# Rotary attention: first-pass score tiles issued in twos on opposite row halves

## Chip, cores and metric

One core of a Trainium2 chip runs the whole kernel. The metric is device time in microseconds, the median of the runs. "TensorE", "VectorE", "ScalarE", "GpSimd" and "SyncE" are the core's engines (PE, DVE, ACT, POOL and SP in the rows).

## Reference

The kernel computes one block over x of shape (4, 1024, 128): a rotary attention, a gated feed-forward layer, an attention with a relative position bias, and the feed-forward layer again, each on the layer norm of x and added to x. The change touches only the rotary attention:

```python
# H = 16 heads, D = 8, scale = D ** -0.5; B, T, C = 4, 1024, 128
qkv = (x @ Wqkv).reshape(B, T, 3, H, D).transpose(2, 0, 3, 1, 4)
q, k, v = qkv[0], qkv[1], qkv[2]
q, k = _apply_rope(q, cos, sin), _apply_rope(k, cos, sin)
att = jnp.einsum('bhqd,bhkd->bhqk', q, k) * scale
att = jnp.where(causal[None, None], att, -jnp.inf)
att = jax.nn.softmax(att, axis=-1)
out = jnp.einsum('bhqk,bhkd->bhqd', att, v)
```

## The kernel before

The 64 (batch, head) pairs are worked off in 16 units of 4 heads (`UNITS`, `G4`). Each q and k is kept as three bf16 parts, stacked so that one head fills 51 rows of a 64-row half of the partitions: heads 0 and 2 of a unit lie on the lower row half, heads 1 and 3 on the upper one (`q_side`, `k_side`). A score matmul therefore uses 64 rows of the array.

**First pass.** Softmax needs each query's row maximum. `scores1` (TensorE, L762 to L774) computes scores with queries on the partitions, and `banks` (VectorE, L704 to L711) reduces them. Work is cut into tiles of one PSUM bank, 128 queries by 512 keys or a mixture of narrower pieces. `FIRST_PASS` has 9 kinds for each head: 2 masked ones, `DIAGONALS`, each with four diagonal blocks of 128 by 128 (one 128-row matmul writes the causal mask into the bank, L769, four 64-row matmuls add to it, L771); 3 mixed ones (128 + 384 or 256 + 256 keys, two matmuls and two reductions); and 4 whole ones (one matmul, one reduction). With 4 heads that is `TILES` = 36 tiles a unit. Tile n is kind n // 4 of head n % 4, so the 8 masked tiles are the first 8. The tiles go round a ring of three banks (`RING`, banks 3 to 5): tile n waits (L767) until tile n - 3 is reduced (`p1_max`).

**Second pass.** A unit has 12 steps, `SECOND_PASS`. In each, `scores2` (L789 to L794) computes one key tile's scores against up to 512 queries for the 4 heads, keys on the partitions. ScalarE takes exponentials (L673), GpSimd zeroes what lies above the diagonal (L595), and `weighted` (L796 to L811, here called W) multiplies them by the values, fp32, the four heads in four column groups. Steps 0 to 3 belong to queries 0 to 511 and are 512, 384, 256 and 128 wide; steps 4 to 8 are 512 wide, steps 9 to 11 384, 256 and 128. The scores of the second pass have a ring of four banks (`RING_2`), which the output's transposes (`o_transposed`, L817, after steps 1 and 5) and the transposed maxima (L823, after step 8) pass through as well.

**How the passes interleave.** TensorE works in program order. `IN_A_STEP` gives it within a step: scores of head 0, a place, head 1, a place, head 2, a place, head 3, a place, and the weighted product of the step before. `interleave` deals the 36 first-pass tiles of a later unit out to the 48 places in proportion to each step's width. Steps 7 to 11 of unit u hold the first tiles of unit u + 2 (`LATER` = 7), steps 0 to 6 the remaining tiles of unit u + 1. Before step 0 of unit 0 there is a start in which unit 0's 36 tiles and unit 1's early ones run by themselves. VectorE follows the same list of places. At step 7 it joins the maxima (`join_max`), at steps 3 and 7 it takes a reciprocal.

Of the kernel before, what the change touches and what calls it, by code (L numbers as in the profile page):

```python
# [20 lines left out]
P = 128  # L21
# [19 lines left out]
G4 = 4  # L41
# [404 lines left out]
DIAGONALS = [([(qt, qt, 1, qt % TPC) for qt in range(lo, lo + TPC)], [(0, TPC, 1, 0, lo)]) for lo in (0, TPC)]  # L446
# [4 lines left out]
FIRST_PASS = DIAGONALS + BEFORE  # L451
# [4 lines left out]
STEPS = len(SECOND_PASS)  # L456
DIAG_STEPS = [s for s, (qc, kt, _) in enumerate(SECOND_PASS) if kt >= qc * TPC]
TILES = G4 * len(FIRST_PASS)
RING = 3
RING_2 = 4  # L460
assert TILES % RING == 0


IN_A_STEP = (0, "place", 1, "place", 2, "place", 3, "place", "product")
SLOTS_1 = IN_A_STEP.count("place")


# [4 lines left out]
def interleave():  # L472

    weight = [CH - off + P for _, _, off in SECOND_PASS for _ in range(SLOTS_1)]
    order = list(range(LATER * SLOTS_1, STEPS * SLOTS_1)) + list(range(LATER * SLOTS_1))
    out, at, seen = [None] * len(weight), 0, 0
    for place in order:
        seen += weight[place]  # L480
        upto = -(-TILES * seen // sum(weight))
        out[place] = (at, upto)
        at = upto
    return out


PLACES = interleave()
EARLY = PLACES[-1][1]

# [21 lines left out]
def rope_attention(nc, g, block, f):  # L511
# [4 lines left out]
    with ExitStack() as c:  # L516
# [7 lines left out]
        p1_done, p1_max = sem("p1_done"), sem("p1_max")  # L524
# [9 lines left out]
        psS = [bank(7), bank(0), bank(1), bank(2)]  # L534
        ps1 = [bank(RING + n) for n in range(RING)]
        psO = bank(6)
# [4 lines left out]
        def q_side(i, h):  # L541
            return stack[i][(h % 2) * HALF:(h % 2 + 1) * HALF, 0, h // 2, :]

        def k_side(i, h):
            return stack[i][(h % 2) * HALF:(h % 2 + 1) * HALF, 1, h // 2, :]

        @block.sync
        def _(sp):
            sp.wait_ge(g.lrow_stored, 16)
            sp.wait_ge(g.later_loaded, 48)  # L550

            def max_rows(u, i):
                sp.wait_ge(m_row, u + 1)
                for p in range(2):
                    rows = slice(p * HALF + ROW_M, p * HALF + ROW_M + 3)
                    sp.dma_start(stack[i][rows, 0, :, :], mrow[p * 6 * NQ:(p + 1) * 6 * NQ, :]).then_inc(m_loaded, 16)

            def bias_rows(h):

                sp.dma_start(g.lrep[ds(h, 1), :, :], g.lsmall[ds(h, 1), :].unsqueeze(1).broadcast_to([1, P, LROW])).then_inc(g.lrow_stored, 16)  # L560

            def half(u, i):
                max_rows(u + 1, (i + 1) % 3)
                if not (isinstance(u, int) and u + 3 >= UNITS):
                    sp.wait_ge(s2_done, G4 * STEPS * (u + 1))
                    load_stack(sp, g, u + 3, i)
                bias_rows(u)

            max_rows(0, 0)
            half(0, 0)  # L570
            with sp.Fori(0, (UNITS - 4) // 3) as v:
                for k in range(3):
                    half(v * 3 + (k + 1), (k + 1) % 3)
            half(UNITS - 3, (UNITS - 3) % 3)
            half(UNITS - 2, (UNITS - 2) % 3)
            bias_rows(HEADS - 1)


            sp.wait_ge(v_unit, UNITS)
            sp.wait_ge(o_norm, 2 * HEADS // G4)  # L580
            front_sync(sp, g, f, False)
            sp.wait_ge(g.lrow_stored, 16 * (HEADS + 1))
            for i in range(3):
                sp.wait_ge(st_loaded[i], LOADS * 16 * len([u for u in range(UNITS) if u % 3 == i]))
# [117 lines left out]
        @block.vector  # L702
        def _(dve):
            def banks(u, lo, hi):  # L704
                for n in range(lo, hi):
                    h, (_, reductions) = n % G4, FIRST_PASS[n // G4]
                    dve.wait_ge(p1_done, u * TILES + (n + 1))
                    for col, tiles, w, kind, qt in reductions:
                        src = ps1[n % RING][:, col * P:(col + tiles * w) * P].rearrange("p (t k) -> p t k", t=tiles)
                        ins = dve.reduce_max(mx[:, kind, (h % 2) * 2 + h // 2, qt:qt + tiles], src, AX.X)  # L710
                    ins.then_inc(p1_max, 1)  # L711

            def join_max(u):
                dve.wait_ge(p1_max, TILES * (u + 1))
                if u > 0:
                    dve.wait_ge(mmax3, u)
                dve.reduce_max(m_all[:, :], mx[:, :, :, :].rearrange("p k h q -> p (h q) k"), AX.X).then_inc(joined, 1)
                dve.wait_ge(joined, u + 1)

            def reciprocal(n):  # L720
                dve.wait_ge(o_in, n + 1)
                dve.reciprocal(rden[:, :, :], o_raw[:, :, :, HD_A]).then_inc(o_rden, 1)

            def half(u, first, ahead=True, after=True):
                for s in range(STEPS):
                    if ahead and s == LATER:
                        join_max(u + 1)
                    for slot in range(SLOTS_1):
                        if ahead if s < LATER else after:
                            banks(u + 1 if s < LATER else u + 2, *PLACES[s * SLOTS_1 + slot])  # L730
                        if slot == 0:
                            if s == 3 and not first:
                                reciprocal(u * 2 - 1)
                            if s == TPC + 3:
                                reciprocal(u * 2)
                    if not ahead and s == 5:
                        front_vector_stream(dve, g, f, False)
                    if not ahead and s == 8:
                        front_vector_normal(dve, f)

            dve.memset(mx[:, :, :, :], LOW).then_inc(mx_set, 1)
            dve.wait_ge(mx_set, 1)
            dve.wait_ge(g.ffn_in_place, 3)
            dve.memset(psO, 0.0).then_inc(o_cleared, 1)
            banks(0, 0, TILES)
            join_max(0)
            banks(1, 0, EARLY)
            half(0, True)
            for u in range(1, UNITS - 3):
                half(u, False)  # L750
            half(UNITS - 3, False)
            half(UNITS - 2, False, True, False)
            half(UNITS - 1, False, False, False)
            reciprocal(2 * UNITS - 1)

        @block.tensor
        def _(pe):
# [2 lines left out]
                pe.wait_ge(st_loaded[i], n * (LOADS * 16))  # L760

            def scores1(u, i, lo, hi):  # L762
                for n in range(lo, hi):
                    h, (products, _) = n % G4, FIRST_PASS[n // G4]
                    diagonal = n // G4 < len(DIAGONALS)
                    if not (isinstance(u, int) and u == 0 and n < RING):
                        pe.wait_ge(p1_max, u * TILES + (n + 1 - RING))  # L767
                    if diagonal:
                        pe.matmul(ps1[n % RING], g.identb[:, :], g.maskq[:, :], start=True, stop=False)  # L769
                    for qt, k0, w, col in products:  # L770
                        ins = pe.matmul(ps1[n % RING][:, col * P:(col + w) * P], q_side(i, h)[:, qt * P:(qt + 1) * P],  # L771
                                        k_side(i, h)[:, k0 * P:(k0 + w) * P], start=not diagonal,
                                        stop=not diagonal or qt == products[-1][0])
                    ins.then_inc(p1_done, 1)  # L774

            def ring_free(kind, n):

# [47 lines left out]
            def half(u, i, first, ahead=True, after=True, filled=0):  # L825
                pe.wait_ge(m_loaded, 32 * (u + 1))
                for s in range(STEPS):
                    place = 0
                    for what in IN_A_STEP:
                        if isinstance(what, int):  # L830
# [120 lines left out]
def front_vector_stream(dve, g, f, second):  # L951

    dve.wait_ge(f.att_T if second else f.added_mm, 1)
    dve.wait_ge(f.xb_ready, 1)
    dve.tensor_tensor(f.xc[0][:, :, :], f.tiles(f.psA), f.xb[:, :, :], ALU.add).then_inc(f.xc_ready, 1)
    dve.wait_ge(f.xc_ready, 1)
    for t in range(TPC):
        ins = dve.bn_stats(f.stat[:, t, :], f.xc[0][:, t, :])
    ins.then_inc(f.stats_done, 1)
    wait_alone(dve, f.stats_done, 1, g.seen_dve)  # L960
    for t in range(TPC):
        ins = dve.bn_aggr(f.mv[:, t, :], f.stat[:, t, :])
    ins.then_inc(f.aggr_done, 1)
    dve.wait_ge(f.aggr_done, 1)
    dve.tensor_scalar_add(f.ve[:, :], f.mv[:, :, 1], EPS).then_inc(f.var_ready, 1)
# [844 lines left out]
```

## Time and profile before

| | |
|---|---|
| runs | 1881.56 us median of 3 (1877.53 to 1884.18) |
| profiled execution | 1880.88 us, span 1879.1 us |
| TensorE busy, mean granted clock | 1793.7 us (95%), 0.979 |
| VectorE busy | 1328.2 us (71%) |
| ScalarE busy | 1154.0 us (61%) |
| GpSimd busy | 614.0 us (33%) |

The rotary attention takes some 450 us of the span, the attention with bias most of what comes after 600 us. A matmul's busy time lasts from its start to its modelled end and includes a wait in the pipeline, so that overlapping matmuls are counted once and a high share alone does not show a bound. A granted clock of 1.00 is 2.4 GHz and 0.50 is 1.2 GHz.

### The profile page before, as it was taken

How to read it: one execution, taken by the hardware profiler on the slowest of the kernel's cores; microseconds unless marked ns; L12 is line 12 of the kernel's file. 1: busy time of each engine (PE TensorE's matmuls, PEld its weight loads, DVE VectorE, ACT ScalarE, POOL GpSimd, SP SyncE). 2: the span in 40 equal slices, each digit the busy share in tenths (PEclk: the TensorE clock that was granted, in tenths of full speed). 3: DMA queues.
4: the chain of work that ended last, by engine and by line, in shares of the span. 5: the costliest groups of instructions: out<-in, count | busy, mean ns of one | idle time of the engine just before them, and what ended most of it. 6: DMA issues, size and time to landing. Idle time of an engine off the chain costs nothing. (4 is left out here: it accounts for less than half of the span.)

```text
span 1879.1 us, 41474 instructions
## 1 busy us (share of the span) xinstructions
PE 1793.7 (95%) x13817; PEld 1002.2 (53%) x13817; DVE 1328.2 (71%) x4097; ACT 1154.0 (61%) x2671; POOL 614.0 (33%) x955
## 2 busy tenths in 40 slices
PE   6799999999988889999999999999999999999998
PEld 3323333333334456666666666666666666666643
DVE  6778888888827766666676676676676766666754
ACT  5438778778873356666666666566666666666522
POOL 6613223322332233333333333333333333333311
PEclk9769999999999999999999999999999999999999
DMA  4501111111101110010110100100100100100011
GB/s 123 155 1 45 32 38 45 39 31 45 28 27 45 51 43 24 27 41 23 34 33 23 38 30 23 38 30 23 38 29 23 40 27 23 45 23 23 30 40 40
DMA packets 61864, 71.17 MB, mean 38 GB/s; under 512 B 8098, under 2 KB 50882, under 8 KB 61734
## 3 DMA queue, kind: packets, MB, share of 16 engines
q1 hardware_dynamic: 61318, 68.49, 11.8%
q10 hardware_dynamic: 416, 1.25, 0.2%
q8 instruction: 45, 0.74, 0.2%
q14 instruction: 85, 0.70, 0.1%
HBM read 36.84 MB, written 11.56 MB: 26 GB/s over the span
## 5 line engine op out<-in xcount | busy, mean ns | idle before, releaser
L1461 POOL TENSOR_SCALAR room<-room,b_rden 128x768 f32<-128x768 f32 (+7 forms) x512 | 376.5, 748 | 745.6 <-DVE b_rden L1549 742.2
L1541 DVE CUSTOM_DVE_ANT_0 room<-ps,band 128x768 f32<-128x768 f32 (+7 forms) x512 | 386.9, 756 | 184.4 <-PE ps L1651 132.3
L1493 ACT ACTIVATE room<-room,b_neg_max 128x768 f32<-128x768 f32 (+7 forms) x512 | 398.6, 779 | 65.8 <-DVE b_neg_max L1545 60.9
L710 DVE TENSOR_REDUCE row_max<-ps 128x1 f32<-128x512 f32 (+4 forms) x768 | 369.6, 548 | 66.1 <-PE ps L771 64.3
L1504 ACT COPY probsT<-ps 128x512 f32<-128x512 f32 (+3 forms) x384 | 203.9, 531 | 277.8 <-PE ps L1662 277.6
L1662 PEld LDWEIGHTS ps<-identf,room 128*128 128x128 f32 x2304 | 262.4, 141 | 197.7 <-issue 118.8
L673 ACT ACTIVATE probs<-ps 128x512 f32<-128x512 f32 (+3 forms) x768 | 324.5, 507 | 63.2 <-PE ps L793 54.8
L1662 PE MATMUL ps<-identf,room 128*128 128x128 f32 x2304 | 351.1, 279 | 2.1 <-ACT probsT L1504 2.0
L1651 PE MATMUL ps<-pair_qk 64*128 64x512 f32 (+3 forms) x1536 | 318.9, 520 | 4.6 <-DVE b_max L1541 4.4
L771 PE MATMUL ps<-stack 64*128 64x128 bf16 (+3 forms) x1152 | 204.4, 287 | 8.2 <-DVE row_max L710 7.1
L1559 DVE COPY probsT<-ps 128x512 f32<-128x512 f32 (+3 forms) x384 | 188.2, 490 | 17.9 <-PE ps L1662 16.8
L1651 PEld LDWEIGHTS ps<-pair_qk 64*128 64x128 f32 x1536 | 127.2, 186 | 112.3 <-issue 93.1
L793 PE MATMUL ps<-stack 64*128 64x512 bf16 (+3 forms) x768 | 183.5, 331 | 1.5 <-ACT probs L673 0.6
L809 PE MATMUL ps<-probs,v_unit 128*9 128x512 f32 (+3 forms) x1536 | 160.9, 491 | 7.3 <-POOL probs L595 5.3
L595 POOL TENSOR_SCALAR_AFFINE_SELECT probs<-probs 128x256 f32<-128x256 f32 x256 | 103.1, 408 | 196.6 <-ACT probs L673 191.4
L1675 PE MATMUL ps<-probsT,room 128*64 128x128 f32 x2304 | 154.9, 279 | 0.0
L1675 PE MATMUL ps<-probsT,pair_v 128*64 128x128 f32 x2304 | 154.0, 278 | 0.0
L1566 DVE COPY room<-ps 128x128 f32<-128x128 f32 x256 | 73.4, 287 | 102.1 <-PE ps L1675 102.0
L1627 PE MATMUL ps<-x_normT,w_pair 128*128 (+1 forms) x256 | 137.6, 621 | 0.0
L1675 PEld LDWEIGHTS ps<-probsT,room 128*64 128x64 f32 x2304 | 123.9, 137 | 25.6 <-issue 23.8
L1675 PEld LDWEIGHTS ps<-probsT,pair_v 128*64 128x64 f32 x2304 | 123.1, 136 | 25.7 <-issue 23.3
L771 PEld LDWEIGHTS ps<-stack 64*128 64x128 bf16 x1152 | 74.9, 96 | 102.8 <-DVE row_max L710 66.7
(175 smaller groups left out, 1725.0 us busy)
## 6 DMA issues: line engine op xcount, KB each, us to landing
batch_xT<-x_normT SPq DMA_DIRECT2D x33, 512.0 KB, 2.9
band<-bias_rows_dram SPq DMA_DIRECT2D x64, 128.0 KB, 2.1
stack<-qk_parts_dram SPq DMA_DIRECT2D x64, 96.0 KB
qk_parts_dram<-room SPq DMA_DIRECT2D x6, 768.0 KB, 4.9
stack<-qk_parts_dram SPq DMA_DIRECT2D x64, 64.0 KB
bias_rows_dram<-bias_rows_once_dram SPq DMA_DIRECT2D x16, 192.0 KB, 3.6
w_pair<-L_attn_b_Wq SPq DMA_DIRECT2D x33, 64.0 KB, 1.9
w_pair<-L_attn_b_Wk SPq DMA_DIRECT2D x33, 64.0 KB, 2.0
```

What stands on the lines that cost most here:

```text
L673: act.activation(pt[s % 3][:, h, off:CH], ring("scores", u * (G4 * STEPS) + G4 * s + h)[:, off:CH], ACT.Exp, scale=float(HD_A) ** -0.5).th ...
L710: ins = dve.reduce_max(mx[:, kind, (h % 2) * 2 + h // 2, qt:qt + tiles], src, AX.X)
L771: ins = pe.matmul(ps1[n % RING][:, col * P:(col + w) * P], q_side(i, h)[:, qt * P:(qt + 1) * P], k_side(i, h)[:, k0 * P:(k0 + w) * P], sta ...
L793: pe.matmul(ring("scores", n)[:, off:CH], k_side(i, h)[:, kt * P:(kt + 1) * P], q_side(i, h)[:, qc * CH + off:(qc + 1) * CH], start=True, ...
L1461: pool.tensor_scalar(p, p, rden[:, t % SLOTS, h:h + 1], 1.0, ALU.mult, ALU.mult).then_inc(norm_done, 1)
L1493: act.activation(p, p, ACT.Exp, bias=mneg[:, t % SLOTS, h:h + 1], scale=1.0 / HD_B, accum_out=den[:, t % SLOTS, h:h + 1]).then_inc(exp_don ...
L1504: act.copy(pT[t % 2][:, h, q * GROUP:q * GROUP + nb, :].rearrange("p n q -> p (n q)"), psT[(g0 + q) % 2][:, 0:nb * P]).then_inc(t_out[mine ...
L1541: dve.tensor_tensor_reduce(out=sc[:, slot, h, 0:w], in0=psS[h][:, 0:w], in1=band[par][:, h, T - w:T], scale=1.0, scalar=LOW, op0=ALU.add, ...
L1559: dve.tensor_copy(pT[t % 2][:, h, q * GROUP:q * GROUP + nb, :].rearrange("p n q -> p (n q)"), psT[(g0 + q) % 2][:, 0:nb * P]).then_inc(t_o ...
L1651: ins = pe.matmul(psS[h][:, lo:hi], qk[par][rows, 0, qt * P:(qt + 1) * P], qk[par][rows, 1, lo:hi], start=True, stop=True)
L1662: ins = pe.transpose(psT[n % 2][:, (b % GROUP) * P:(b % GROUP + 1) * P], sc[:, t % SLOTS, h, b * P:(b + 1) * P], g.identf[:, :])
L1675: ins = pe.matmul(psO[h * HD_B:(h + 1) * HD_B, at:at + P], v[par][:, b, h * HD_B:(h + 1) * HD_B], pT[t % 2][:, h, b, :], start=b == 0, sto ...
```

## The change

The first pass no longer goes kind by kind over four heads. `ORDER_1` lists tiles in twos: the same kind for heads 0 and 1, or for heads 2 and 3. One head of a pair lies on the lower row half, the other on the upper one. The four masked pairs are each followed by 3 or 4 of the 14 plain pairs. `scores1` takes the two tiles of a pair together: it waits for both banks, writes both masks where there are any, and then issues each product for one tile and at once for the other. The ring still has three banks. Each step has two places instead of four, and each place gets an even number of tiles. The second pass issues heads 0 and 1 next to each other, and heads 2 and 3. The number of matmuls, masks and reductions stays the same.

```diff
+def first_pass_order():
+
+    masked = [(f, x) for f in range(len(DIAGONALS)) for x in range(2)]
+    plain = [(f, x) for f in range(len(DIAGONALS), len(FIRST_PASS)) for x in range(2)]
+    pairs = []
+    for n, pair in enumerate(masked):
+        pairs += [pair] + plain[n * len(plain) // len(masked):(n + 1) * len(plain) // len(masked)]
+    return [(f, 2 * x + k) for f, x in pairs for k in range(2)]
+
+
+ORDER_1 = first_pass_order()
...
-IN_A_STEP = (0, "place", 1, "place", 2, "place", 3, "place", "product")
+IN_A_STEP = (0, 1, "place", 2, 3, "place", "product")
...
-        upto = -(-TILES * seen // sum(weight))
+        upto = 2 * -(-TILES // 2 * seen // sum(weight))
...
-                    h, (_, reductions) = n % G4, FIRST_PASS[n // G4]
+                    f, h = ORDER_1[n]
+                    reductions = FIRST_PASS[f][1]
...
-                for n in range(lo, hi):
-                    h, (products, _) = n % G4, FIRST_PASS[n // G4]
-                    diagonal = n // G4 < len(DIAGONALS)
-                    if not (isinstance(u, int) and u == 0 and n < RING):
-                        pe.wait_ge(p1_max, u * TILES + (n + 1 - RING))
-                    if diagonal:
-                        pe.matmul(ps1[n % RING], g.identb[:, :], g.maskq[:, :], start=True, stop=False)
+                for n in range(lo, hi, 2):
+                    f = ORDER_1[n][0]
+                    products, diagonal = FIRST_PASS[f][0], f < len(DIAGONALS)
+                    for k in range(2):
+                        if not (u == 0 and n + k < RING):
+                            pe.wait_ge(p1_max, u * TILES + (n + k + 1 - RING))
+                        if diagonal:
+                            pe.matmul(ps1[(n + k) % RING], g.identb[:, :], g.maskq[:, :], start=True, stop=False)
                     for qt, k0, w, col in products:
-                        ins = pe.matmul(ps1[n % RING][:, col * P:(col + w) * P], q_side(i, h)[:, qt * P:(qt + 1) * P],
-                                        k_side(i, h)[:, k0 * P:(k0 + w) * P], start=not diagonal,
-                                        stop=not diagonal or qt == products[-1][0])
-                    ins.then_inc(p1_done, 1)
+                        for k in range(2):
+                            h = ORDER_1[n + k][1]
+                            ins = pe.matmul(ps1[(n + k) % RING][:, col * P:(col + w) * P], q_side(i, h)[:, qt * P:(qt + 1) * P],
+                                            k_side(i, h)[:, k0 * P:(k0 + w) * P], start=not diagonal,
+                                            stop=not diagonal or qt == products[-1][0])
+                            if qt == products[-1][0]:
+                                ins.then_inc(p1_done, 1)
```

## Rows read from the trace of the kernel before

**Rows 1.** The page's head and its busy times.

```profile
span 1879.1 us, 41474 instructions
...
PE 1793.7 (95%) x13817; PEld 1002.2 (53%) x13817; DVE 1328.2 (71%) x4097; ACT 1154.0 (61%) x2671; POOL 614.0 (33%) x955
```

**Rows 2.** Windows: the start, one unit, its steps 0-6, its steps 7-11.

```profile
core 0: us, PE busy (x) PEld busy (x) DVE busy (x) ACT busy (x) POOL busy (x), PEclk, DMA share, GB/s
77.58:104.43 26.85, 24.73 (x80) 6.65 (x80) 22.97 (x48) 0.54 (x2) 2.97 (x2) 0.50 0.26 79
...
367.24:394.61 27.37, 26.62 (x237) 8.78 (x235) 23.50 (x52) 22.10 (x55) 8.11 (x23) 1.00 0.14 40
367.24:382.07 14.83, 14.35 (x122) 4.30 (x119) 13.64 (x30) 12.89 (x33) 4.14 (x11) 1.00 0.25 70
382.07:394.61 12.54, 12.27 (x119) 4.48 (x117) 9.86 (x23) 9.21 (x24) 3.96 (x12) 1.00 0.02 4
```

**Rows 3.** Waits in that unit: total us, times, longest us.

```profile
DVE row_max L710 <- PE ps L771: 3.7, 5, 1.2
```

**Rows 4.** Timeline, steps 1 and 4 to 6: start us, us, engine, line [idle before].

```profile
369.89 0.41 POOL L595 TENSOR_SCALAR_AFFINE_SELECT probs<-probs 128x256 f32<-128x256 f32 x1 [0.57 <-ACT probs L673]
...
376.31 1.28 DVE L710 TENSOR_REDUCE row_max<-ps 128x1 f32<-128x512 f32 x2
...
376.51 0.39 PE L793 MATMUL ps<-stack 64*128 64x512 bf16 x1
...
376.74 0.38 PE L793 MATMUL ps<-stack 64*128 64x512 bf16 x1
...
377.46 2.12 ACT L673 ACTIVATE probs<-ps 128x512 f32<-128x512 f32 x4
...
377.65 0.39 PE L771 MATMUL ps<-stack 64*128 64x512 bf16 x1
...
378.24 0.39 PE L771 MATMUL ps<-stack 64*128 64x512 bf16 x1
...
378.56 1.05 PE L809 MATMUL ps<-probs,v_unit 128*9 128x512 f32 x8
...
379.54 0.66 PE L817 MATMUL ps<-identf,oT 128*128 128x128 f32 x4
...
380.12 0.39 PE L793 MATMUL ps<-stack 64*128 64x512 bf16 x1
380.13 0.39 PE L771 MATMUL ps<-stack 64*128 64x512 bf16 x1
...
380.58 0.69 DVE L710 TENSOR_REDUCE row_max<-ps 128x1 f32<-128x512 f32 x1 [0.60 <-PE ps L771]
```

**Rows 5.** Timeline of the start: masked tiles, then a full VectorE.

```profile
80.80 0.61 PE L769 MATMUL ps<-mask_query_key,identb 128*128 128x512 bf16 x1
81.34 0.61 PE L771 MATMUL ps<-stack 64*128 64x128 bf16 x4
81.88 0.61 PE L769 MATMUL ps<-mask_query_key,identb 128*128 128x512 bf16 x1
...
86.31 12.83 DVE L710 TENSOR_REDUCE row_max<-ps 128x4 f32<-128x512 f32 x32 [0.39 <-PE ps L771]
```

**Rows 6.** Timeline: weighted products of 384, 256 and 128 columns.

```profile
372.81 0.83 PE L809 MATMUL ps<-probs,v_unit 128*9 128x384 f32 x8
...
374.10 0.62 PE L809 MATMUL ps<-probs,v_unit 128*9 128x256 f32 x8
...
376.17 0.41 PE L809 MATMUL ps<-probs,v_unit 128*9 128x128 f32 x8
```

**Rows 7.** Timeline, step 8: a masked tile, and when VectorE reads it.

```profile
386.29 0.39 PE L769 MATMUL ps<-mask_query_key,identb 128*128 128x512 bf16 x1
386.61 0.23 PE L771 MATMUL ps<-stack 64*128 64x128 bf16 x1
...
387.05 2.65 DVE L710 TENSOR_REDUCE row_max<-ps 128x4 f32<-128x512 f32 x4 [1.25 <-PE ps L771]
```

## The prediction

> **What bounds the kernel now.** I read the page first: TensorE shows 1793.7 us of work in a span of 1879.1 us [rows 1]. That does not make TensorE the bound, because a matmul that waited inside its pipeline still counts. So next came the windows of one unit. A unit of the rotary attention, counted from the first second-pass matmul of its step 0 to that of the next unit, takes 27.37 us: 14.83 us for steps 0 to 6 and 12.54 us for steps 7 to 11 [rows 2]. VectorE, which reduces the first-pass tiles, is busy for 23.50 us of it, ScalarE for 22.10 us. In steps 0 to 6 VectorE is nearly full (13.64 of 14.83 us), in steps 7 to 11 it is not (9.86 of 12.54 us) [rows 2]. The waits put a number on that: VectorE lacked a first-pass tile for 3.7 us of this unit, in 5 waits [rows 3].
>
> Then the timeline, for what each handover takes. A 512-column first- or second-pass matmul hands TensorE to the next after 0.22 us (376.51 to 376.74), and two on opposite row halves start together (380.12 and 380.13) [rows 4]. The first-pass matmul of 380.13 is read by VectorE from 380.58, 0.45 to 0.46 us later. Two reductions that end at 377.59 (376.31 and 1.28 long) are spaced 0.60 us, each is 0.68 long, and the matmul they free starts at 377.65: a bank comes free 0.74 us after its reduction began [rows 4]. A tile reduced in two parts takes 0.66 us: the 32 reductions of 12.83 us [rows 5] are 12 such tiles and 8 whole ones, (12.83 - 0.08 - 8 x 0.60) / 12; its bank is free about 0.80 us after it began. A change between the 64-row and the 128-row shape costs 0.10 us: 378.24 to 378.56 is 0.32, not 0.22 [rows 4]. The weighted product W then keeps TensorE for 0.98 us at 512 columns (378.56 to 379.54), 0.07 less than its shown 1.05; so its 0.83, 0.62 and 0.41 for narrower steps count 0.76, 0.55 and 0.34 [rows 6]. The output's transposes take 0.58 us (379.54 to 380.12). Exponentials of 512 columns follow each other at 0.49 us (four in 2.12) [rows 4].
>
> **The change.** Three parts belong together. First, the two matmuls of a head pair now share the array. That removes up to 0.22 us of TensorE for each pair: worth something only where TensorE sets the pace. Second, masked tiles leave steps 7 and 8, which hold eight of them now; one costs 0.32 us of mask (386.29 to 386.61) and another 0.33 for products and the way back [rows 7], so such a step takes 4 x 0.65 + 0.32 + 0.98 = 3.9 us. Third, which is the cost: a pair needs two of three banks. A single tile n waits for the reduction of n-3, and VectorE still has two tiles in hand. A pair n, n+1 waits for n-2, and VectorE has one, 0.60 us. From the start of reduction n-2: bank free at 0.74, tile readable 0.46 later, 1.20 us, exactly two reductions of 0.60. There is no slack left; whatever else TensorE does at that moment is VectorE idle time.
>
> For a masked pair it is worse. Both masks precede the products: second mask 0.22, change of shape 0.10, four rounds of products started over 0.17, last one 0.22 long, handover 0.04 to 0.07. A reduction starts about 0.75 us after the second mask, as now after a single mask (386.29 to 387.05) [rows 7], but with only one tile in hand instead of two.
>
> **The walk.** I carry these prices through the twelve steps in TensorE's order: scores 0 and 1, pair, scores 2 and 3, pair, W of the step before. The changed code deals out 2, 4, 2, 2, 4, 4, 2, 4, 4, 4, 2, 2 tiles to steps 0 to 11; masked pairs come first in steps 7, 9, 1 and 4. Before, they were 3, 3, 3, 1, 4, 4, 3, 4, 4, 3, 2, 2. Zero is the first score of step 0, with the last tile's reduction begun at 0.17.
>
> Step 0: pair at 0.31, W (128 wide) 0.85 to 1.19. Step 1: score 1 waits for the exponential that frees its bank, 1.55; masks at 1.81 and 2.03, reductions from 2.78; the second pair must wait for that bank, 3.52, W 3.84 to 4.82, transposes to 5.41. Step 2: pair 5.52 (VectorE was dry from 5.18 to 5.98), W to 6.77. Step 3: pair 7.03, and W waits for GpSimd's zeroing (0.41 us, [rows 4], behind the exponential and two handovers): 7.54 to 8.09. Step 4: masks 8.41 and 8.63, reductions from 9.38, second pair 10.12, W to 10.78. Step 5: pairs at 11.32 and 12.52, W 12.84 to 13.82, transposes to 14.41. Step 6: pair 14.63, W to 16.15. So steps 0 to 6 take 16.15 us against 14.83.
>
> Step 7: masks 16.47 and 16.69, reductions from 17.44, second pair 18.18, W to 19.48. Step 8: pairs 19.70 and 20.96, W to 22.26, the transpose of the maxima 0.19 (an estimate: a 128-column matmul and both changes) to 22.45. Step 9: masks 22.71 and 22.93, reductions from 23.68, second pair 24.42, W to 25.72. Step 10: pair 25.94, W to 27.03. Step 11: pair 27.34, W waits for the zeroing, 27.85 to 28.40. Steps 7 to 11: 12.25 us against 12.54. The unit comes to 28.40 us against 27.37. Of the two old masked steps much is won back (6.3 us where they took some 8), and it is spent again: on masked pairs in steps 1, 4 and 9, each some 0.65 us, and on VectorE running dry behind W and the transposes. VectorE's own work does not change: it idles 1.0 us more per unit.
>
> Fifteen units run steps 0 to 6 with first-pass tiles and fourteen run steps 7 to 11 so: 15 x 1.32 - 14 x 0.29 = +15.7 us.
>
> **The start.** The first 36 tiles run with nothing beside them, at a granted clock of 0.50 (1.2 GHz), in 26.85 us [rows 2]. Mask to products is 0.54 us there, the four products 0.61 [rows 5]. A plain matmul there takes some 0.61 us, an estimate from those products, so a plain pair cycles in 0.74 + 0.61 + 0.07 = 1.42 us instead of 1.20, eight times: +1.7. A split pair cycles in about 1.48 instead of 1.33, six times: +0.9. A masked pair takes 0.74 + 0.54 + 0.61 + 0.07 = 1.96 instead of 2 x 1.08 (80.80 to 81.88 is one tile [rows 5]), four times: -0.8. The next unit's early tiles were 8 masked and 7 plain ones (8 x 1.08 + 7 x 0.66 = 13.3 us) and become 4 and 12 (2 x 1.96 + 6 x 1.48 = 12.8): -0.5. Together +1.3 us.
>
> The sum is +17.0 us. The profiled execution took 1880.88 us, 1.8 more than its span, so it would take 1897.9; the median of the runs is 1881.56, which gives 1898.5 us.
>
> **Unknown prices.** Two things have no row. One is the pair of tiles whose matmuls increment the same semaphore in turn: at best nothing, at most a handover of 0.06 us (377.59 to 377.65) [rows 4]; I take nothing, since the first tile decides. With 0.06 in all 18 pairs the sum grows by 16 us. The other is a masked pair's eight small products sharing the array: at best 0.22 us in all; if they don't share, 0.44. Four masked pairs x 0.22 x 14 is 12 us more. Below: a masked pair whose first mask starts before its partner's bank is free could save up to 0.22, again 12 us.
>
> The Trainium skill (TensorE: Matmul & The Clock Gate, The cost: per-tile semaphore tail) says that increments by matmuls that end together serialize, about 26 ns each. No row here has such a pair; with it on every pair, 0.026 x 18 x 14.5 would add some 7 us.
>
> **Rivals.** *Faster, 0.17.* TensorE's saving decides: masked pairs hide behind other tiles. For it: steps 7 and 8 are TensorE's now and VectorE idles 2.7 us of those five steps. Against it: the bank count above. If the masked pairs cost VectorE nothing, the two masked steps come down from 8.0 to about 6.2 us and nothing is paid elsewhere: -1.8 x 14 = -25, 1856 us. It decides from the point where a pair costs 0.065 us less than in my walk (17 / 14.5 / 18). The Trainium skill (TensorEngine Tiling, Theoretical Speedup) gives up to 2x for contractions of 64 rows or fewer; its PSUM Bottleneck paragraph says that the evacuation gains nothing from it.
>
> *No change, 0.08.* Masked pairs cost half of my 0.65 us: 4 x 0.33 = 1.3 us per unit off, which leaves 1880 to 1884 us.
>
> *Much slower, 0.04.* The opposite halves don't overlap in this order. About 0.22 us on scores and pair ahead of each W, some 0.4 in ten steps: 4 us per unit, 1955 us. Rows at 380.12 and 380.13 speak against it.
>
> *Forecast, 0.71*: lockstep of pairs and banks, own range 1886 to 1913. What a measurement of this kernel can tell from no change is about 0.3%, 5.6 us. Faster by more: 0.17. Within: 0.08. Slower: 0.75. The range takes the forecast's bounds and part of the cases below: 1870 to 1913.
>
> **What would show it.** Units of about 28.4 us; VectorE's wait for first-pass matmuls up from 3.7 to near 5 us per unit, longest behind masks and transposes; its busy time unchanged at 23.5; steps 7 and 8 near 6.3 us instead of 8, steps 1 and 4 longer; paired matmuls 0.00 to 0.01 us apart. I am wrong if VectorE's idle per unit falls, or if plain pairs follow each other on VectorE with gaps of over 0.06 us even where TensorE was free.

## The result

The changed kernel takes 1911.02 us (median of 4 runs, 1907.63 to 1914.92) against 1881.8 us before (4 runs, 1877.53 to 1884.18): a ratio of 1.0165, 95% interval 1.0148 to 1.0182. It is slower by 29 us; 17 were forecast. Of the four runs, the two with a mean granted clock of 0.976, the profiled one among them, take some 6 us more than the two at 0.979.

### The profile page after: what moved, and what is told of

The parts are those of the page before. It is cut to its first block and busy times, and to the rows that moved or that the text cites. A ratio compares the mean times of both kernels' runs of the same rounds, so it can differ in the third digit from the quotient of the medians.

```text
span 1911.9 us, 41651 instructions
## 1 busy us (share of the span) xinstructions
PE 1745.0 (91%) x13771; PEld 980.8 (51%) x13817; DVE 1336.9 (70%) x4097; ACT 1148.2 (60%) x2671; POOL 611.6 (32%) x955
## 5 line engine op out<-in xcount | busy, mean ns | idle before, releaser
L724 DVE TENSOR_REDUCE row_max<-ps 128x1 f32<-128x512 f32 (+4 forms) x768 | 377.2, 550 | 89.9 <-PE ps L788 84.1
L686 ACT ACTIVATE probs<-ps 128x512 f32<-128x512 f32 (+3 forms) x768 | 317.0, 508 | 78.4 <-PE ps L811 75.0
L788 PE MATMUL ps<-stack 64*128 64x128 bf16 (+3 forms) x1152 | 119.6, 285 | 81.3 <-DVE row_max L724 81.3
L811 PE MATMUL ps<-stack 64*128 64x512 bf16 (+3 forms) x768 | 134.7, 333 | 2.5 <-ACT probs L686 0.6
L788 PEld LDWEIGHTS ps<-stack 64*128 64x128 bf16 x1152 | 46.3, 96 | 155.2 <-DVE row_max L724 125.4
```

What stands on the lines that cost most here:

```text
L686: act.activation(pt[s % 3][:, h, off:CH], ring("scores", u * (G4 * STEPS) + G4 * s + h)[:, off:CH], ACT.Exp, scale=float(HD_A) ** -0.5).th ...
L788: ins = pe.matmul(ps1[(n + k) % RING][:, col * P:(col + w) * P], q_side(i, h)[:, qt * P:(qt + 1) * P], k_side(i, h)[:, k0 * P:(k0 + w) * P ...
```

## The profile after

The page's head and busy times of the changed kernel, to be read against [rows 1]:

```profile
span 1911.9 us, 41651 instructions
...
PE 1745.0 (91%) x13771; PEld 980.8 (51%) x13817; DVE 1336.9 (70%) x4097; ACT 1148.2 (60%) x2671; POOL 611.6 (32%) x955
```

TensorE's busy time fell by 49 us and the span grew by 33. The windows show where, in the order of [rows 2]: the start, one unit (from the first second-pass matmul of step 0), its steps 0 to 6, its steps 7 to 11, and last a stretch that has no counterpart before.

```profile
77.51:106.95 29.44, 14.30 (x78) 4.14 (x80) 23.97 (x48) 0.58 (x2) 3.02 (x2) 0.50 0.23 73
...
388.18:417.28 29.10, 24.05 (x236) 7.56 (x235) 24.02 (x52) 21.71 (x54) 8.07 (x23) 1.00 0.13 37
388.18:404.66 16.48, 13.82 (x132) 4.50 (x130) 13.41 (x24) 12.62 (x31) 3.81 (x10) 1.00 0.21 63
404.66:417.28 12.62, 10.23 (x110) 3.06 (x107) 10.61 (x29) 9.09 (x24) 4.25 (x13) 1.00 0.02 4
...
311.20:314.20 3.00, 3.00 (x15) 0.93 (x16) 1.29 (x2) 0.42 (x2) 0.00 (x0) 0.50 0.02 5
```

A unit takes 29.10 us instead of 27.37. Nearly all of it is in steps 0 to 6 (16.48 against 14.83 us); steps 7 to 11, which lost half of their masked tiles, are no faster (12.62 against 12.54 us). Pairing did what it says to TensorE, whose busy time per unit fell from 26.62 to 24.05 us. VectorE's work stayed (24.02 against 23.50 us), with 1.2 us more idle. The Trainium skill (TensorEngine Tiling, PSUM Bottleneck) says that tiling speeds up TensorE but not the evacuation of PSUM, here VectorE's reductions; these rows agree.

The waits of that unit, against [rows 3], with those of TensorE's weight loads (PEld) beside them, first after, then before:

```profile
PEld ps L788 <- DVE row_max L724: 6.8, 8, 1.1
DVE row_max L724 <- PE ps L788: 4.7, 6, 0.9
```

```profile
PEld ps L771 <- DVE row_max L710: 3.2, 7, 0.7
```

Each waits for the other, VectorE for a tile (4.7 us, 3.7 before) and TensorE for a bank (6.8 us, 3.2 before). The timeline of step 1 shows one round of it (first TensorE, then VectorE): the second mask (the record of the first is missing), eight small products, the plain pair, W, and the reduction that follows the products.

```profile
390.23 0.38 PE L784 MATMUL ps<-mask_query_key,identb 128*128 128x512 bf16 x1 [0.16 <-DVE row_max L724]
390.55 0.40 PE L788 MATMUL ps<-stack 64*128 64x128 bf16 x8
...
391.82 0.39 PE L788 MATMUL ps<-stack 64*128 64x512 bf16 x2 [0.71 <-DVE row_max L724]
392.14 1.05 PE L827 MATMUL ps<-probs,v_unit 128*9 128x512 f32 x8
...
390.98 0.69 DVE L724 TENSOR_REDUCE row_max<-ps 128x4 f32<-128x512 f32 x1 [0.79 <-PE ps L788]
```

VectorE sat dry for 0.79 us until 390.98, 0.75 us after the second mask (390.23), as [rows 7] had it for a single mask. Its reduction ended at 391.67. The plain pair started at 391.82: 0.15 us later, where a single tile needed 0.06 (377.59 to 377.65 in [rows 4]). The two matmuls of the pair run as one: x2 in 0.39 us.

One thing more is new. In step 5 of units 6, 7 and 10 TensorE ran at a granted clock of 0.50 for some 3 us (the last window above). In unit 6:

```profile
311.16 1.89 PE L827 MATMUL ps<-probs,v_unit 128*9 128x512 f32 x8
312.99 1.11 PE L835 MATMUL ps<-identf,oT 128*128 128x128 f32 x4
```

W and the transposes took 1.89 and 1.11 us where they take 1.05 and 0.66 [rows 4]; those three units are 30.6 us long, 1.5 more than their neighbours. Together 4.6 us of this profile's 33.

## The experiments

All are compared with the kernel before, run beside them. "Unit" is the time from the first exponential of unit 9 to that of unit 10; before it is 27.36 us.

**one_wait.** A plain pair waits once: the second bank's count implies the first's.

```diff
-                        if not (u == 0 and n + k < RING):
+                        if (k == 1 or diagonal) and not (u == 0 and n + k < RING):
```

> The changed kernel, but a plain pair waits once, for its second bank, which implies the first. Theory 1 (a pair takes two of three banks, so VectorE has one tile in hand): that remains, and only the second waiting instruction goes, about 0.09 us on those pairs that VectorE's release holds up (P L788 starts 0.15 us after the reduction ends, 0.06 before). That is some 0.7 us per unit, 10 us in all: near 1901 us, still 1% slower than before. Rival A (the second wait is the whole loss): 1882 us or less. Rival B (the extra 0.09 us lies in sharing the array, not in the wait): no change, 1911 us.

1900.86 us (1899.21 to 1901.62), 1.0107 of before, interval 1.0090 to 1.0124. Its unit and step 1:

```profile
378.98:407.51 28.53, 23.85 (x232) 7.27 (x233) 23.69 (x52) 21.71 (x54) 8.06 (x22) 1.00 0.13 37
```

```profile
382.11 0.39 PE L788 MATMUL ps<-stack 64*128 64x512 bf16 x2 [0.62 <-DVE row_max L724]
...
381.36 1.89 DVE L724 TENSOR_REDUCE row_max<-ps 128x4 f32<-128x512 f32 x3 [0.87 <-PE ps L788]
```

The reduction of 381.36 is 0.69 us long and ends at 382.05, and the pair starts at 382.11: the handover is 0.06 us again, and three reductions take 1.89 us, which leaves no gap between them. The unit is 0.56 us shorter than the changed kernel's 29.09, and no unit of this profile had the slow clock. Theory 1's number, 1901 us, was met; the second wait is 10 us of the loss, and the larger part stays. The 0.56 us lie in the six steps that hold two pairs (1, 4, 5, 7, 8 and 9), some 0.09 us in each.

**twos_unpaired.** Order, places and heads as changed, but each tile waits for its own bank and is issued whole.

```diff
-                for n in range(lo, hi, 2):
-                    f = ORDER_1[n][0]
+                for n in range(lo, hi):
+                    f, h = ORDER_1[n]
...
-                            pe.wait_ge(p1_max, u * TILES + (n + k + 1 - RING))
+                        pe.wait_ge(p1_max, u * TILES + (n + 1 - RING))
...
```

> The changed kernel's order, places and heads in twos, but each tile waits for its own bank alone (n - 3) and is issued complete before the next. Theory 1 (pairing the banks costs the time): VectorE keeps two tiles in hand, its waits fall from about 6 us per unit to 3 or less, and the kernel comes to 1865 to 1885 us. Rival C (places of two and heads in twos are the loss, not the banks): stays at 1900 or above. The 1.2 GHz stretch in step 5 of some units should go with VectorE's idle time.

1884.08 us (10 runs, 1881.27 to 1884.71), 1.0018, interval 1.0009 to 1.0028.

```profile
366.86:394.56 27.70, 25.74 (x231) 8.73 (x233) 23.84 (x52) 21.71 (x55) 8.05 (x22) 1.00 0.14 38
```

Unpairing gives back 17 us more: 0.83 us per unit, and 4.2 us in the start (the first exponential of unit 0 comes at 116.3 us, in one_wait at 120.4). TensorE is busier by 1.9 us in the unit, and the unit is shorter. The number is Theory 1's (pairing costs the time), and rival C as the whole cause falls. Which part of pairing costs it, this run does not tell: it gives back the bank claimed early and the second mask ahead of the products at once. VectorE's wait in the unit is 3.8 us, a little above the 3 that I expected.

**spread_singles.** The kernel before with the new list of tiles alone: single tiles, four places a step.

```diff
...
-                    h, (products, _) = n % G4, FIRST_PASS[n // G4]
-                    diagonal = n // G4 < len(DIAGONALS)
+                    f, h = ORDER_1[n]
+                    products, diagonal = FIRST_PASS[f][0], f < len(DIAGONALS)
...
```

> The kernel before with one part of the change alone: masked tiles spread among plain ones (same list of tiles), each tile single, four places a step, heads one by one. Theory 1 (spreading is good in itself and paid for only because pairs leave VectorE one tile): steps 7 and 8 fall from 3.9 and 4.0 us to about 3, units from 27.4 to about 26.4, 1860 to 1872 us, faster than before. Rival D (a masked tile outside steps 7 and 8 costs VectorE as much as it saves there): 1882 us or more.

1873.96 us (1873.38 to 1874.80), 0.9963, interval 0.9951 to 0.9976, 2 us above the stated range. Unit 27.01 us:

```profile
362.01:389.02 27.01, 25.46 (x231) 8.52 (x233) 23.90 (x52) 22.08 (x54) 8.06 (x22) 1.00 0.14 39
```

Spreading helps single tiles, by 0.35 us per unit, a third of what I expected. Steps 7 and 8, counted between their first exponentials, fall from 3.90 and 4.04 us to 3.19 and 2.89, but steps 9 and 4 grow from 1.79 and 2.39 to 2.81 and 2.90. The rest of the 7 us is in the start, where unit 0's first exponential comes at 116.7 us instead of 119.7.

**heads_in_twos.** The kernel before with heads in twos and two places in a row.

```diff
-IN_A_STEP = (0, "place", 1, "place", 2, "place", 3, "place", "product")
+IN_A_STEP = (0, 1, "place", "place", 2, 3, "place", "place", "product")
```

> The kernel before with another part alone: heads 0 and 1, and 2 and 3, next to each other, with two places in a row behind each pair; tiles single and in the old order. Theory 1: within 0.5% of before, 1873 to 1891 us. Rival C (heads in twos hold TensorE up for ScalarE): 1895 us or more.

1889.17 us (1888.68 to 1892.20), 1.0051, interval 1.0033 to 1.0070. Unit 28.00 us:

```profile
373.07:401.07 28.00, 26.72 (x236) 9.01 (x234) 23.70 (x52) 21.61 (x55) 8.07 (x23) 1.00 0.14 39
```

This is inside the stated band, but it is no zero: bunching costs 8 us by itself. Nearly the same step, from spread_singles to twos_unpaired (which also deals tiles out in even numbers), costs 0.69 us per unit. Heads in twos and places in twos were not tried apart.

**masked_one_by_one.** one_wait, with masked tiles issued singly and plain ones in pairs.

```diff
+                    if diagonal:
+                        for m in (n, n + 1):
+                            h = ORDER_1[m][1]
+                            if not (u == 0 and m < RING):
+                                pe.wait_ge(p1_max, u * TILES + (m + 1 - RING))
+                            pe.matmul(ps1[m % RING], g.identb[:, :], g.maskq[:, :], start=True, stop=False)
...
+                        continue
```

> one_wait (unit 28.53 us, 1901 us), with the masked tiles issued singly, each on its own bank, and plain tiles still in pairs. Theory 1 as my walk has it: the masked pairs carry most of what pairing costs, since two masks and a change of shape stand before the first readable tile; of the 0.83 us per unit between one_wait (28.53) and twos_unpaired (27.70) at least 0.6 comes back, unit 27.7 to 27.95 us, 1885 to 1893 us. Rival E (plain pairs carry it, because a bank is claimed a tile early at every W): unit 28.3 us or more, 1897 us or more.

1884.97 us (10 runs, 1882.53 to 1887.79), 1.0022, interval 1.0012 to 1.0032, at the lower end of the stated range.

```profile
368.02:395.73 27.71, 24.88 (x231) 8.46 (x233) 23.84 (x52) 21.71 (x54) 8.11 (x22) 1.00 0.14 38
```

And VectorE's waits there, for masked tiles (L787) and for plain ones (L799):

```profile
DVE row_max L724 <- PE ps L787: 2.4, 4, 0.7
...
DVE row_max L724 <- PE ps L799: 1.4, 2, 0.8
```

The unit is that of twos_unpaired to 0.01 us. So in this order the four masked pairs carry the whole 0.83 us, 0.2 us each, and 8 of a unit's 36 tiles decide over pairing; plain pairs with one wait neither cost nor give anything in a unit. Rival E falls. In the start, at half clock, it is otherwise: unit 0's first exponential comes at 118.1 us here, 1.8 after twos_unpaired (plain pairs) and 2.3 before one_wait (masked pairs).

What a masked pair pays for can be read in step 9, first in one_wait, then in twos_unpaired:

```profile
401.37 0.61 PE L784 MATMUL ps<-mask_query_key,identb 128*128 128x512 bf16 x2
402.34 0.69 DVE L724 TENSOR_REDUCE row_max<-ps 128x4 f32<-128x512 f32 x1 [0.79 <-PE ps L788]
```

```profile
388.63 0.39 PE L783 MATMUL ps<-mask_query_key,identb 128*128 128x512 bf16 x1
389.39 0.69 DVE L724 TENSOR_REDUCE row_max<-ps 128x4 f32<-128x512 f32 x1 [0.57 <-PE ps L785]
```

From the first mask to VectorE it takes 0.97 us with two masks and 0.76 with one, and VectorE's idle time before it differs by 0.22 us, the distance from one such matmul to the next. Neither mask waited for a bank. In both kernels the first one follows the score ahead of it by 0.26 us, and in one_wait the reduction that frees the second mask's bank had ended well before that mask started: 0.72, 0.55, 0.95 and 0.71 us in steps 1, 4, 7 and 9. So the price of a masked pair is the second mask ahead of the first product, and not the bank that it claims early.

**pairs_masked_first.** one_wait, with the masked pairs first as before.

```diff
-        pairs += [pair] + plain[n * len(plain) // len(masked):(n + 1) * len(plain) // len(masked)]
+        pairs += [pair]
+    pairs += plain
```

> one_wait with the four masked pairs first, as the masked tiles were before, instead of among plain ones. By my prices a step with two masked pairs takes about 3.7 us (steps 7 and 8: 0.8 and 0.4 us longer than in one_wait), and steps 9, 1 and 4 get 0.4 to 0.7 us each back: unit about 28.1 us, 1893 us, so spreading masked pairs is no gain at all. Rival F (spreading is the part that helps): 1906 us or more.

1888.71 us (1887.96 to 1892.46), 1.0045, interval 1.0031 to 1.0060. Unit 27.80 us, 0.3 below my figure:

```profile
373.46:401.26 27.80, 24.59 (x236) 7.65 (x233) 23.90 (x52) 21.50 (x54) 8.10 (x22) 1.00 0.14 39
```

The time is 4 us below my figure too. Spreading, which gives single tiles 7 us, costs pairs 12. Steps 7 and 8 take 3.54 and 3.80 us here, 3.22 and 2.89 in one_wait; steps 9, 1 and 4 take 2.65, 2.20 and 2.39 instead of 3.24, 2.94 and 2.89. Rival F falls.

With the masked tiles first, pairs cost nothing: the unit is 27.80 us against 28.00 in heads_in_twos, where single tiles are bunched in the same way, and the two kernels take the same time (1.0045 and 1.0051 of before). So the 0.83 us above is the price of masked pairs that are spread among plain ones, and not of pairs as such.

**ring4_before and ring4_pairs.** The kernel before, and one_wait, with four banks for the first pass and three for the second.

```diff
-RING = 3
-RING_2 = 4
+RING = 4
+RING_2 = 3
...
-        psS = [bank(7), bank(0), bank(1), bank(2)]
-        ps1 = [bank(RING + n) for n in range(RING)]
+        psS = [bank(7), bank(0), bank(1)]
+        ps1 = [bank(2 + n) for n in range(RING)]
```

> The kernel before with four first-pass banks and three for the second pass. The control for the next run: one bank less for the exponentials, one more for VectorE. Steps 7 and 8 stay TensorE's. 1870 to 1910 us, no theory hangs on it alone.

> one_wait with four first-pass banks and three for the second pass. Theory 1 (two of three banks in one pair): with four banks VectorE has two tiles in hand again, so that the distance to ring4_before is at most +5 us (it was +20 us with three banks); VectorE's waits for first-pass tiles fall below those of one_wait (78 us in all). Rival G (number of banks is not what holds VectorE): distance +15 us or more.

ring4_before: 1918.00 us (1.0192, interval 1.0173 to 1.0211), 8 us above the stated range, unit 29.68 us. ring4_pairs: 1899.12 us (1.0097, interval 1.0080 to 1.0114), unit 28.38 us. Their units, and the waits for VectorE's banks that are left in ring4_pairs:

```profile
386.84:416.52 29.68, 26.89 (x234) 8.98 (x233) 23.90 (x51) 22.33 (x55) 8.16 (x22) 1.00 0.13 36
```

```profile
370.84:399.22 28.38, 25.56 (x232) 7.63 (x233) 23.56 (x53) 21.99 (x54) 8.20 (x22) 1.00 0.13 38
```

```profile
PEld ps L788 <- DVE row_max L724: 0.7, 2, 0.4
```

With three banks one_wait is 20 us behind the kernel before, with four it is 19 us ahead of it. How much of that turn belongs to pairs is not shown: the two kernels also differ in the order of the tiles and in the bunching, and single tiles in the new order were not run with four banks. What the fourth bank does by itself is seen between one_wait and ring4_pairs. TensorE's weight loads wait 0.7 us for VectorE's banks instead of 6.3, and the unit is only 0.15 us shorter, since ScalarE's ring pays for the bank: the loads of the second pass wait 9.7 us per unit for exponentials instead of 4.4 (10.8 instead of 4.7 in ring4_before). Unit 15, which has no first-pass tiles, takes 31.7 us in ring4_before and 30.5 in ring4_pairs from its first exponential to its last, 23.5 in the kernel before; a part of it runs at half clock in both. VectorE's wait over the whole kernel is 73 us against one_wait's 78, and in the unit it is 4.7 us in both. The expectation said below 78, but had more in mind: with one more bank VectorE was fed no better in the unit. That agrees with masks that had not waited for a bank, though the slower second pass could hide a gain.

**spread_even, spread_flipped, even_flipped.** From spread_singles: each masked tile alone among plain ones; the upper row half first in each two; both.

```diff
-    return [(f, 2 * x + k) for f, x in pairs for k in range(2)]
+    return [(f, 2 * x + 1 - k) for f, x in pairs for k in range(2)]
```

```diff
+    masked = [(f, h) for f in range(len(DIAGONALS)) for h in range(G4)]
+    plain = [(f, h) for f in range(len(DIAGONALS), len(FIRST_PASS)) for h in range(G4)]
+    out = []
+    for n, tile in enumerate(masked):
+        out += [tile] + plain[n * len(plain) // len(masked):(n + 1) * len(plain) // len(masked)]
+    return out
```

> spread_singles (1874 us, unit 27.01 us), with the eight masked tiles each alone among three or four plain ones instead of in twos. If the cost of a masked tile (0.75 us from its mask to VectorE, 0.65 us of TensorE) is hidden by the two tiles that VectorE has in hand, one alone is hidden better than two in a row: steps 4, 7 and 9 (2.9 to 3.2 us) get shorter, unit 26.5 to 26.9 us, 1866 to 1873 us. If TensorE's sum of work in the step decides, it stays at 1874 us.

> spread_singles with the upper row half first in each two, so that the score of head 0 (lower half) is followed by a tile of the upper half and they share the array where the tile's bank is free. Each shared start is worth up to 0.22 us of TensorE, but only behind W, where TensorE is late: unit 26.6 to 27.0 us, 1867 to 1874 us. Rival (VectorE's release times each tile anyway): no change from 1874 us.

> spread_even and spread_flipped together: single masked tiles among plain ones, heads of a tile in the order 1, 0, 3, 2. If the two small gains (3 us each against spread_singles) add up, 1867 to 1869 us; if a masked tile alone shifts the even and odd places so that the halves coincide again, 1871 us as either alone.

In that order: 1871.22 us (0.9954, interval 0.9940 to 0.9967), 1870.65 us (0.9953, 0.9940 to 0.9967) and 1869.72 us (0.9942, 0.9928 to 0.9955). The first two lie in their stated ranges, the third between its two cases. Units of 27.04, 26.96 and 26.98 us: against spread_singles' 27.01 there is nothing to see in a steady unit. spread_even's unit was to be 26.5 to 26.9 us: steps 4 and 9 do get shorter (2.39 us each), but steps 2 and 8 get longer by as much. The last 3 us are rather the start (unit 0's first exponential at 112.7 us in spread_even, 116.7 in spread_singles). The three can't be told from each other. The combined version has the lowest median of the study, 0.6% below the kernel before.

**after_again.** The changed kernel once more.

> The changed kernel once more, for the stretches at a granted clock of 0.5 inside the units: in the first profile step 5 ran 1.5 us longer in units 6, 7 and 10. If they come from TensorE's own gaps against a clock of the chip's they are there again, in a like number but in other units; if they were a disturbance they are gone and the unit is 29.1 us throughout.

1910.29 us in one run, span 1908.5 us. Units 1 to 11 and 13 are all 29.09 us, so the slow stretches in step 5 were not there; unit 15 had one (a granted clock of 0.78 over 7.9 us):

```profile
555.10:563.00 7.90, 7.06 (x50) 2.41 (x52) 0.25 (x1) 5.63 (x15) 2.45 (x6) 0.78 0.14 49
```

They come and go between executions of one kernel. What sets one off was not isolated. Unit 15 is not peculiar to pairs: in the profile of spread_even it has 3.4 us at a granted clock of 0.50 too (from 519.9 us).

## Why the prediction was right, and where it was short

**Right for plain pairs, too wide for masked ones: what binds.** A plain pair does start when VectorE frees its second bank (0.06 us after it in one_wait, 0.15 in the changed kernel), so that it has no slack. The masked pairs were to suffer from the same count, "only one tile in hand instead of two"; in one_wait their banks had been free for 0.5 us and more. Of the two reasons that the prediction gives for them, "both masks precede the products" is the one that the runs show, and it is 0.22 us.

**Right: the masked pairs' delay.** 0.75 us from second mask to reduction was forecast and measured, and in a unit they alone carry what pairing costs (masked_one_by_one). My "some 0.65 us each" was a price against a VectorE that never waits; pairing itself is 0.2 us of it, and nothing where the masked pairs come first.

**Right: zero slack of a plain pair with the handover that I used.** In one_wait three reductions take 1.89 us without a gap, and its unit of 28.53 us is the walk's 28.40 to 0.13 (between first exponentials, steps 0 to 6 take 16.38 us where the walk has 16.15, and steps 7 to 11 take 12.15 where it has 12.25).

**Mis-sized: the handover from VectorE's bank to the pair.** The step that failed is "the matmul they free starts at 377.65", 0.06 us, carried over to pairs. The changed code waits twice in a row before a plain pair, and the pair starts 0.15 us after the reduction. The prediction had a price of this size among its unknowns, a handover of up to 0.06 us for each pair, 16 us in all, but laid it on the two increments and took nothing for it. The runs put it on the waiting side; on the other, plain pairs show no net cost per unit (masked_one_by_one). The second wait makes 0.56 us per unit and 10 us in all, and the unit 29.1 instead of 28.4. The extra wait was in the diff to be read. That 1911 lies inside a range that ends at 1913 is in part luck: the room above 1898.5 was made for other prices than the one that came.

**Too small: the start.** +1.3 us were forecast. Unit 0's first exponential comes 2.3 us later (119.7 to 122.0), of which the second wait is 1.6 (120.4 in one_wait). The other 0.7 is what is left of larger terms of both signs, by the first exponentials of the profiles: spreading -3.1, bunching -0.4, plain pairs +1.8, masked pairs +2.3. The forecast had +2.6 for unit 0's plain pairs, -0.8 for its masked ones and -0.5 for the next unit's early tiles. (Two executions of the changed kernel differ by 0.3 us there.)

**Not foreseen: stretches at 1.2 GHz inside the units**, 4.6 us of the first profile.

**The sum.** Thirteen units with 1.73 more, unit 0 with 1.8 (30.78 against 29.01), unit 14 with 1.9, 2.3 in the start and 4.6 for the clock make 33, the whole difference of the spans. Unit 0's share is not firm: in after_again it takes 29.50 us, as the clock rose 4.4 us earlier there. The forecast had 17: 0.7 x 14 + 1 + 4.6 make up 15 of the missing 16.

**The signs named beforehand.** VectorE's wait came to 4.7 us (near 5 forecast), steps 7 and 8 to 6.53 us (404.66 to 411.19; 6.3 forecast), and the matmuls of a pair start within 0.01 us. I would have been wrong with gaps of over 0.06 us between plain pairs where TensorE was free: the reductions start 0.64 us apart there instead of 0.60, so that sign stayed away, but not by much. VectorE's busy time grew by 0.5 us where none was forecast; a reduction that does not overlap the start of the next counts in full, which would explain it.

**The rivals.** "Faster" needed masked pairs that cost VectorE nothing; they cost 0.83 us per unit in this order. It would have been right about its first half, though: singles gain from the same spreading, 7 us. "No change" falls with 1.0165, and with 1.0107 in one_wait as well. "Much slower" falls with TensorE's busy time, 2.6 us less per unit. What I didn't price at all was bunching, the two places and the heads in twos: 0.6 to 0.7 us per unit, 8 us. The walk held it without naming it. Per unit the change is then: spreading -0.35, bunching +0.69, masked pairs +0.83, plain pairs 0.0, the second wait +0.56; in all 27.36 to 29.09. The parts are taken in this order and do not stand alone: spreading is -0.35 for single tiles and +0.73 for pairs (27.80 in pairs_masked_first to 28.53).

## What to carry to other kernels

Sharing the array between two tiles means claiming two buffers at once. In a ring of three that leaves no slack between a buffer freed and the next tile ready: it cost nothing by itself here, but whatever is then added to the handover is paid, and TensorE's saving is worth nothing where the consumer sets the pace. Count, from the start of one reduction, bank free plus tile readable against what the consumer still has in hand. Where tiles have a preparation (here a mask ahead of the products), don't put both preparations ahead of the first product: it cost some 0.2 us for each masked pair and 0.83 us per unit where the masked pairs were spread among plain ones. Don't stack two waits on one semaphore where the higher count implies the lower: it cost 0.09 us each time on the path, 10 us in all. And try the order of the tiles by itself: spread single tiles, without any pairing, were faster than before.

## What was not expected of the hardware

Two waits in a row ahead of a matmul cost 0.09 us more than one, even when both counts come from the same engine (0.15 against 0.06 us). And TensorE, 83% busy in such units (24.05 of 29.10 us), fell to half clock for some 3 us in three of sixteen units in one execution and near the end of the rotary attention in another; in the profiles of the kernel before and of one_wait no unit from the second on shows it. In units 1 to 14 only that one execution of the changed kernel has it, in all the profiles here; in unit 15 the profiles of spread_even and of both four-bank kernels have it as well, so there it does not come from pairs.
